# In every group the last feature block of the second tile pair goes into VectorE's running sum

### Which function is being tuned?

```python
def _L0_rec_ref(inputs, f0, f1, f2):
    x0 = inputs                       # (512, 39, 16)
    xk = inputs
    outs = []
    for W in [f0, f1, f2]:            # (39*39, 128), (128*39, 128), (128*39, 128)
        b, f, d = x0.shape
        g = xk.shape[1]
        z = jnp.einsum('bfd,bgd->bfgd', x0, xk).reshape(b, f * g, d)
        cur = jnp.einsum('bpd,pm->bmd', z, W)
        outs.append(cur)
        xk = cur
    return jnp.sum(jnp.concatenate(outs, axis=1), axis=-1)

h = jnp.concatenate([z, dense_ctx], axis=1)
h = jnp.maximum(h @ W_top1 + b_top1, 0.0)
h = jnp.maximum(h @ W_top2 + b_top2, 0.0)
y = h @ W_top3
```

### Which lines change?

In every group, block 9 (the last odd one) of the second tile pair is no longer scaled by ScalarE and added by GpSimd. VectorE multiplies and adds it into `xd` right after its own block 8 (`fma_extra`, 8 instructions of 128x128 per group), and TensorE's first odd units of the next group wait for these instead of for ScalarE. GpSimd leaves out the addition of that block for both tiles of the pair (two of 128x512 per group). The counts in the waits are adjusted. At the very end VectorE's own chain of additions is one shorter. The core of the diff:

```diff
+EXTRA = NF[-1] * 2
+def extra(G):
+    return True
+def fmas(G):
+    return FMAS * G + EXTRA * sum(extra(g) for g in range(G))
+def scaled_by(G):
+    return SCALED * G - PAIRS * sum(extra(g) for g in range(G))
+def added_by(G):
+    return ADDS * G - PAIRS * sum(extra(g) for g in range(G))
...
                     for step in range(6):
-                        alone = G == GROUPS - 1 and p == 1 and step >= 3
                         if step == 5 and p == 0 and G >= 2:
                             pool.wait_ge(x2_ready, G - 1)
-                        add(G, p, step, 0, alone and step > 3)
-                        if not alone:
-                            add(G, p, step, 1)
+                        if not (step == 3 and p == 1 and extra(G)):
+                            add(G, p, step, 0)
+                            if not (G == GROUPS - 1 and p == 1 and step > 3):
+                                add(G, p, step, 1)
...
                     old_new_g(G, s, 0)
-                    scale(G, s, 0)
-                    scale(G, s, 1)
+                    if not (s == SLOTS - 1 and extra(G)):
+                        scale(G, s, 0)
+                        scale(G, s, 1)
                     old_new_g(G, s, 1)
...
+            def fma_extra(G, i, tt):
+                s, j, tile = SLOTS - 1, BLOCKS - 1, 2 + tt
+                f = FOFF[j] + i
+                if i == 0:
+                    dve.wait_ge(y_ready, UNITS * G + 4 * s + 2 + tt + 1)
+                before = FMAS + 2 * (i - 1) + tt + 1 if i else fma_count(s, NF[j - 1] - 1, tt)
+                dve.wait_ge(fma_done, fmas(G) + before)
+                acc = xd[:, G % GPC, tile, :]
+                nc.vector.scalar_tensor_tensor(out=acc, in0=l2_ps[:, 2 + tt, i * M:(i + 1) * M],
+                                               scalar=e_bd[:, G // GPC % 2, TPG * (G % GPC) + tile, f:f + 1], in1=acc,
+                                               op0=ALU.mult, op1=ALU.add).then_inc(fma_done, 1)
...
                     for i, tt in fma_order(s):
                         fma(G, s, i, tt)
+                    if s == SLOTS - 1 and extra(G):
+                        for i in range(NF[-1]):
+                            for tt in range(2):
+                                fma_extra(G, i, tt)
                     if ahead and 1 <= s <= KT:
                         keep_pair_lo(G + 1, s - 1)
...
-            dve.wait_ge(act_scaled, SCALED * GROUPS)
-            dve.wait_ge(pool_added, ADDS * n + ADDS - 6)
-            s3, s4 = scaled[:, 7, :], scaled[:, 9, :]
-            nc.vector.tensor_tensor(s3, s3, s4, ALU.add).then_inc(last_added, 1)
+            dve.wait_ge(act_scaled, scaled_by(GROUPS))
+            dve.wait_ge(pool_added, added_by(n) + ADDS - 6)
+            s3 = scaled[:, 7, :]
+            nc.vector.tensor_tensor(s3[:, 0:2 * M], s3[:, 0:2 * M], s3[:, 2 * M:4 * M], ALU.add).then_inc(last_added, 1)
...
                 if G > 0 or u >= 4:
                     if j % 2 == 0:
...
+                    elif u < 4 and extra(G - 1):
+                        pe.wait_ge(fma_done, fmas(G) - 1 + tt)
                     else:
-                        pe.wait_ge(act_scaled, SCALED * G + 10 * p + j - 2 + tt)
+                        pe.wait_ge(act_scaled, scaled_by(G) + 10 * p + j - 2 + tt)
```

More of the change, by code:

```diff
@@ L285, in load_e @@
             if c >= 2:
-                queue.wait_ge(fma_done, FMAS * GPC * (c - 1))
-                queue.wait_ge(act_scaled, SCALED * GPC * (c - 1))
+                queue.wait_ge(fma_done, fmas(GPC * (c - 1)))
+                queue.wait_ge(act_scaled, scaled_by(GPC * (c - 1)))
             queue.dma_start(e_bd[:, c % 2], e_dram[c % 2].rearrange("(q p) f -> p q f", p=P)).then_inc(e_in, 16)
@@ L426, in _, with add @@
                 gather(1, f)
[L428 to L432, removed]
+            def add(G, p, step, tt):
+                late = p == 1 and extra(G) and step > 3
+                n = 12 * p + 2 * (step - late) + tt
+                if G == GROUPS - 1 and p == 1 and step > 3:
+                    n = 12 * p + 6 + 2 * (step - 4)
                 if step < 4:
-                    pool.wait_ge(act_scaled, SCALED * G + 10 * p + 2 * (step + 1) + tt + 1)
+                    pool.wait_ge(act_scaled, scaled_by(G) + 10 * p + 2 * (step + 1) + tt + 1)
                 if step > 0:
-                    pool.wait_ge(pool_added, ADDS * G + n - 1)
+                    pool.wait_ge(pool_added, added_by(G) + n - 1)
                 s = [scaled[:, 2 * ja + tt, :] for ja in range(5)]
@@ L509, in scale @@
                     free = (0, 1, 2, 5, 3)[ja]
-                    act.wait_ge(pool_added, ADDS * G + 12 * (p - 1) + 2 * free + tt + 1)
+                    if p == 1:
+                        act.wait_ge(pool_added, added_by(G) + 2 * free + tt + 1)
+                    elif not extra(G - 1):
+                        act.wait_ge(pool_added, added_by(G - 1) + 12 + 2 * free + tt + 1)
+                    elif ja < 4:
+                        act.wait_ge(pool_added, added_by(G - 1) + 12 + 2 * (free - (free > 3)) + tt + 1)
                 e = e_bd[:, G // GPC % 2, TPG * (G % GPC) + tile, :]
@@ L722, in fma @@
                     before = fma_count(s, i - 1, tt) if i else fma_count(s - 1, NF[j - 2] - 1, tt)
-                    dve.wait_ge(fma_done, FMAS * G + before)
+                    dve.wait_ge(fma_done, fmas(G) + before)
                     nc.vector.scalar_tensor_tensor(out=acc, in0=y, scalar=e_col, in1=acc, op0=ALU.mult,
                                                    op1=ALU.add).then_inc(fma_done, 1)
+            def fma_extra(G, i, tt):
[4 more added lines that the diff above has]
+                before = FMAS + 2 * (i - 1) + tt + 1 if i else fma_count(s, NF[j - 1] - 1, tt)
+                dve.wait_ge(fma_done, fmas(G) + before)
+                acc = xd[:, G % GPC, tile, :]
+                nc.vector.scalar_tensor_tensor(out=acc, in0=l2_ps[:, 2 + tt, i * M:(i + 1) * M],
+                                               scalar=e_bd[:, G // GPC % 2, TPG * (G % GPC) + tile, f:f + 1], in1=acc,
+                                               op0=ALU.mult, op1=ALU.add).then_inc(fma_done, 1)
             def join_last(p):
                 n = GROUPS - 1
-                dve.wait_ge(fma_done, FMAS * n + FMAS // 2 * (p + 1))
-                dve.wait_ge(pool_added, ADDS * n + (ADDS // 2 if p == 0 else ADDS - 3))
+                dve.wait_ge(fma_done, fmas(n) + (FMAS // 2 if p == 0 else FMAS + EXTRA))
+                dve.wait_ge(pool_added, added_by(n) + (ADDS // 2 if p == 0 else ADDS - 4))
                 nc.vector.tensor_tensor(xd[:, n % GPC, 2 * p:2 * p + 2], xd[:, n % GPC, 2 * p:2 * p + 2],
@@ L735, in join_x2 @@
             def join_x2(G):
-                dve.wait_ge(fma_done, FMAS * (G + 1))
-                dve.wait_ge(pool_added, ADDS * (G + 1))
+                dve.wait_ge(fma_done, fmas(G + 1))
+                dve.wait_ge(pool_added, added_by(G + 1))
                 nc.vector.tensor_tensor(xd[:, G % GPC], xd[:, G % GPC], xp[:, G % 2], ALU.add).then_inc(x2_ready, 1)
@@ L799, in _ @@
             end, n = CHUNKS - 1, GROUPS - 1
-            dve.wait_ge(act_scaled, SCALED * GROUPS)
-            dve.wait_ge(pool_added, ADDS * n + ADDS - 6)
-            s3, s4 = scaled[:, 7, :], scaled[:, 9, :]
-            nc.vector.tensor_tensor(s3, s3, s4, ALU.add).then_inc(last_added, 1)
+            dve.wait_ge(act_scaled, scaled_by(GROUPS))
+            dve.wait_ge(pool_added, added_by(n) + ADDS - 6)
+            s3 = scaled[:, 7, :]
+            nc.vector.tensor_tensor(s3[:, 0:2 * M], s3[:, 0:2 * M], s3[:, 2 * M:4 * M], ALU.add).then_inc(last_added, 1)
             dve.wait_ge(last_added, 1)
-            nc.vector.tensor_tensor(s3[:, 0:2 * M], s3[:, 0:2 * M], s3[:, 2 * M:4 * M], ALU.add).then_inc(last_added, 1)
+            nc.vector.tensor_tensor(xp[:, n % 2, 3, :], s3[:, 0:M], s3[:, M:2 * M], ALU.add).then_inc(last_added, 1)
             dve.wait_ge(last_added, 2)
-            nc.vector.tensor_tensor(xp[:, n % 2, 3, :], s3[:, 0:M], s3[:, M:2 * M], ALU.add).then_inc(last_added, 1)
-            dve.wait_ge(last_added, 3)
             join_last(1)
@@ L839, in layer2 @@
                         before = u // 4 - 1 if u >= 4 else SLOTS - 1
-                        pe.wait_ge(fma_done, FMAS * (G if u >= 4 else G - 1) +
+                        pe.wait_ge(fma_done, fmas(G if u >= 4 else G - 1) +
                                    fma_count(before, NF[2 * (before % 5)] - 1, tt))
+                    elif u < 4 and extra(G - 1):
+                        pe.wait_ge(fma_done, fmas(G) - 1 + tt)
                     else:
-                        pe.wait_ge(act_scaled, SCALED * G + 10 * p + j - 2 + tt)
+                        pe.wait_ge(act_scaled, scaled_by(G) + 10 * p + j - 2 + tt)
                 cols = slice((2 * p + tt) * P, (2 * p + tt + 1) * P)
```

### What does the profiler show before the change?

The page is one execution under the profiler, slowest core; times in us unless marked ns, Lnnn a source line. Parts: engine busy times, 40 slices in busy tenths (PEclk is TensorE's granted clock), DMA queues, the critical chain, the costliest instruction groups (busy, mean ns, idle before and its releaser), DMA issues.

```text
span 698.2 us, 11270 instructions
## 1 busy us (share of the span) xinstructions
PE 648.6 (93%) x2967; PEld 515.0 (74%) x2967; DVE 562.6 (81%) x1538; ACT 483.5 (69%) x1530; POOL 538.8 (77%) x523
## 2 busy tenths in 40 slices
PE   5449999879999999999999999999999999999977
PEld 4317877667777878887777878887777888887757
DVE  5928999989889898878889898878889898877440
ACT  3506878749887767668887866668887767666750
POOL 6878999949989997978789997975577665657450
PEclk9669999979999999999999999999999999999999
DMA  8297632244212222045212322045211222000000
GB/s 275 59 216 239 193 98 64 25 120 110 65 46 82 62 78 61 4 78 162 72 46 72 73 78 60 5 71 151 86 45 65 74 76 61 0 2 0 1 2 0
DMA packets 70663, 53.70 MB, mean 77 GB/s; under 512 B 55043, under 2 KB 57204, under 8 KB 70262
## 3 DMA queue, kind: packets, MB, share of 16 engines
q1 hardware_dynamic: 58214, 50.84, 25.2%
q0 software_dynamic: 4320, 1.11, 1.7%
q10 hardware_dynamic: 8064, 1.02, 1.0%
HBM read 49.67 MB, written 3.28 MB: 76 GB/s over the span
## 4 chain that ended last, share of the span: by engine, by line
PE 73%; DVE 11%; POOL 6%; issue 4%; DMA 3%; ACT 2%; SPq 1%; DVEq 0%; POOLq 0%
PE l_ps L848 17%; PE l_ps L850 16%; PE l_ps L849 16%; DVE xd L724 6%; PE l_ps L869 5%; PE l_ps L861 4%; POOL scaled L440 3%; PE l_ps L826 2%; PE l_ps L828 2%; PE l_ps L827 2%; DVE xd L739 2%; POOL e_next L414 2%; PE l_ps L952 1%; DMA w<-in_small 1%; ACT scaled L513 1%
## 5 line engine op out<-in xcount | busy, mean ns | idle before, releaser
L513 ACT ACTIVATE scaled<-l_ps,e_bd 128x128 f32<-128x128 f32 x1280 | 347.6, 384 | 108.5 <-PE l_ps L850 105.5
L724 DVE SCALAR_TENSOR_TENSOR xd<-l_ps,e_bd,xd 128x128 f32<-128x128 f32 x1152 | 331.1, 344 | 74.9 <-PE l_ps L850 69.2
L440 POOL TENSOR_TENSOR scaled<-scaled 128x512 f32<-128x512 f32 x192 | 247.0, 1309 | 92.0 <-ACT scaled L513 91.0
L848 PE MATMUL l_ps<-w1h,x1h 128*128 128x512 f32 (+1 forms) x640 | 281.9, 441 | 14.5 <-DVE xd L724 12.9
L850 PE MATMUL l_ps<-w1h,x1l 128*128 128x512 f32 (+1 forms) x640 | 251.0, 392 | 0.0
L849 PE MATMUL l_ps<-w1l,x1h 128*128 128x512 f32 (+1 forms) x640 | 250.5, 391 | 0.0
L848 PEld LDWEIGHTS l_ps<-w1h,x1h 128*128 128x128 f32 x640 | 121.7, 190 | 54.3 <-DVE xd L724 23.3
L414 POOL DMA_INDIRECT e_next<-in_tbl,idx_all x135 | 134.1, 993 | 28.3 <-issue 15.5
L850 PEld LDWEIGHTS l_ps<-w1h,x1l 128*128 128x128 f32 x640 | 121.0, 189 | 26.2
L849 PEld LDWEIGHTS l_ps<-w1l,x1h 128*128 128x128 f32 x640 | 122.0, 191 | 21.2
L442 POOL TENSOR_TENSOR scaled<-scaled 128x512 f32<-128x512 f32 x63 | 79.9, 1291 | 14.8 <-ACT scaled L513 14.5
(11 more groups left out here) (83 smaller groups left out, 409.7 us busy)
## 6 DMA issues: line engine op xcount, KB each, us to landing
shifted<-et_dram SPq DMA_DIRECT2D x48, 468.0 KB
base<-et_dram SPq DMA_DIRECT2D x16, 234.0 KB
base<-et_dram SPq DMA_DIRECT2D x92, 40.0 KB
shifted<-et_dram SPq DMA_DIRECT2D x92, 40.0 KB
gs<-in_f SPq DMA_DIRECT2D x1, 2496.0 KB
w<-in_f SPq DMA_DIRECT2D x1, 2496.0 KB, 9.6
e_next<-in_tbl,idx_all POOLq DMA_INDIRECT x135
shifted<-et_dram SPq DMA_DIRECT2D x48, 44.0 KB
```

The lines of the kernel that those rows point to most:

```text
L440: nc.gpsimd.tensor_tensor(s[step + 1], s[step], s[step + 1], ALU.add).then_inc(pool_added, 1)
L513: last = nc.scalar.activation(scaled[:, 2 * ja + tt, i * M:(i + 1) * M], l2_ps[:, 2 + tt, i * M:(i + 1) * M], ACT.Copy, scale=e[:, FOFF[j] ...
L724: nc.vector.scalar_tensor_tensor(out=acc, in0=y, scalar=e_col, in1=acc, op0=ALU.mult, op1=ALU.add).then_inc(fma_done, 1)
L848: nc.tensor.matmul(y, xh, w1h[:, rows], start=True, stop=False)
```

### How long did it take before?

| | |
|---|---|
| time, median of 3 | 701.43 us (701.07 to 703.35) |
| time of the profiled execution | 700.0 us |
| its span | 698.2 us |
| PE busy | 648.6 us (93%) |
| DVE (VectorE) busy | 562.6 us (81%) |
| ACT (ScalarE) busy | 483.5 us (69%) |
| POOL (GpSimd) busy | 538.8 us (77%) |

### Faster or slower?

New time over old: 1.0286, so slower.

The changed kernel takes 722.3 us (720.62 to 724.0) against 702.2 us before (both medians of four): ratio 1.0286, 95% interval 1.0249 to 1.0323. It is 20 us slower; the forecast was 711 us with a range up to 720 us.

The account below looks back on a forecast made before the run. TensorE was taken to set the pace in later groups, VectorE close behind. Terms: 701.4 + 21 (boundaries) - 8.5 (join and clock) - 3 (gather groups) + 0.3 (tail) = 711 us, range 700 to 720.

Parts of the forecast that it names:

- The price of a boundary: At each group's end, eight more VectorE multiply-adds delay slot 0: about 1.3 us, up to 2.4 where VectorE is late; 20 to 22 us.
- The wait for the odd banks: At the next group's start TensorE wants the odd banks at 555.49; the seventh extra multiply-add ends at 555.7: 0.2 us wait.
- What GpSimd's relief gives back: GpSimd's two fewer additions per group were to return 8.5 us at one join and its clock, 3 us in gather groups.
- this join and the clock behind it: Join at 134.73: two groups' relief, 5.2 us of additions, nearly removes its wait and the clock holds; 8 to 9 us back.
- shorter waits for GpSimd in the groups with gathers: In the groups with gathers, VectorE's waits for GpSimd were to shrink, giving about 3 us back.
- The tail: At the kernel's end, eight multiply-adds in a row against ScalarE's parallel scaling, less one addition: 0.3 us more.
- The way named as strongest to the other side: Gather groups: GpSimd's lateness causes most VectorE lag, 2.6 us per group returns, slack hides boundaries; 696 us; faster overall 0.13.

### Why was the prediction wrong?

**The main cause of the 20 us is VectorE's eight extra multiply-adds ahead of the next group's first slot.** They take 2.07 us per group. Added alone to the kernel before, into a scratch tile and with the work of ScalarE and GpSimd and all waits of TensorE kept, they made it 27.0 us slower (728.3 us against 701.3). Taken out of the changed kernel, with TensorE's waits for them, they made it 29.4 us faster (692.95 against 722.3). The relief of ScalarE and GpSimd gave 8.4 us back without the extra work (701.3 to 692.95) and 6.0 us beside it (728.3 to 722.3). The forecast had 21 us for the extra work and 11.5 us for the relief, and missed on both in the same direction.

**The price of a boundary: right in mechanism, too small in sum.** The forecast went through one boundary: the extra work ends 2.4 us later, the reduction and slot 0 follow (a slot is two feature blocks of one pair of tiles), and TensorE stands at the first even bank of slot 1, which VectorE has not yet read, for 1.3 us where VectorE had idle time and for up to 2.4 us where it had none. The stops are there, in the chain too. Groups 13 and 14 grew by 1.2 us each, and group 12, ahead of which VectorE ran without a pause, by 2.1 us. What was too small is how often VectorE is late: 21 us for fifteen boundaries is little more than fifteen times 1.3, and in the changed kernel TensorE stood twice at nine of the fifteen boundaries, 0.72 to 0.90 us for an odd bank and then 0.66 to 0.88 us in slot 1, and only at six of them for 0.65 or 0.66 us in slot 1 alone. The wait for the odd banks, put at 0.2 us for a boundary where VectorE had idle time, only takes over a part of the one stop where VectorE is late: in group 12 of the kernel with the work added and the old waits kept, TensorE stood 1.86 us in slot 1 instead of 0.72 and 0.88. Put at 20 to 22 us, the groups differ by 24.9 us between the changed kernel and the one with the block left out. That the clock differed between the two adds little to this sum: it cost the changed kernel some 1.6 us more in group 0 and 1.5 us more in group 1, and the other kernel some 1.6 us more in each of groups 4 and 8.

**What GpSimd's relief gives back: this step failed.** The join is VectorE's addition of GpSimd's sum `xp` to its own `xd`, once in each group for the group before it. The forecast read the join that took 6.98 us as a wait for GpSimd's unfinished sum, and from that took two sums: 8.5 us for this join and the clock behind it, and 3 us for shorter waits for GpSimd in the groups with gathers. The trace of before refutes the reading: the sum was finished at 130.03 and the join began at 134.73. It then stood until the end of a row of six GpSimd additions, 133.67 to 141.10. With one gather moved, so that this row was cut, and with no work taken from any engine, the join took 1.04 us and group 2 took 33.13 us instead of 41.55, the clock in it going from 0.88 to 1.00. The join reads two tiles in SBUF, and so do the additions. The Trainium skill, "SBUF — State Buffer", section "Who interferes with whom", says that a VectorE instruction with two SBUF inputs contends with a GpSimd instruction that reads SBUF, and that the order of issue decides which of them is held up. The trace agrees that they hold each other up, and shows more: the join waited through six additions, not one.

By that mechanism the relief is no gain in itself; it only shifts where the join falls among the additions. In group 2, with the block left out, the join took 1.31 us and the group lost 8.1 us: the size forecast, for another reason. With VectorE's extra work added and GpSimd not relieved at all, the join of group 2 took 1.32 us just as well, and the group lost 4.8 us in spite of the extra work. In groups 4 and 8 the shift that came with the block left out moved the join from the middle of a pair of additions to its start, about 1.74 to 2.98 us, and in group 1 it went from 1.49 to 2.94 us; in groups 5 and 9 it went the other way, about 3.0 to 1.53. The groups other than 2 grew by 2.3 us in sum, although group 0 gained 1.6 us by its clock, where 3 us had been booked as a gain. That is a miss of 5.3 us. In the changed kernel the stop behind the join of group 1 also came with a clock of 0.96, some 1.5 us of that group's 5.1.

**The tail.** Put at +0.3 us, and the stretch behind group 14 is 0.3 us longer; that agreement is luck. Up to the last join it is 0.9 us shorter, with one addition fewer ahead of the join and another of 128x256 in 0.41 us instead of 0.83, and behind the join 1.2 us longer, at a clock of 0.91 over the last 38 us against 0.96. The same code took 63.92 us there instead of 65.29 in the changed kernel with one gather moved, and 66.30 instead of 64.99 in the kernel before with it moved.

**The sum.** In the profiled executions the boundaries cost 24.9 us instead of 21, group 2 gave 8.1 instead of 8.5, the other groups lost 2.3 instead of gaining 3, the tail cost 0.3. The rest is 1.2 us in the stretch ahead of group 0, which varied between 53.05 and 56.60 us among the six profiled kernels, with the kernel before at the low end; no run shows it to be an effect of the change. The way named as strongest to the other side, GpSimd's lateness behind most of VectorE's lag, had the same wrong reading in it: at every one of the fifteen joins of the kernel before, GpSimd's sum was ready 4.7 to 10.6 us earlier; VectorE waited for its turn, not for a result.

**What stays open.** Which stop of TensorE is followed by a lower clock was not settled: in the changed kernel a stop of 2.43 us in group 1 was followed by 0.91 over 20 us, and one of 2.46 us in group 4 by 1.00, while with the work added alone one of 1.86 us was followed by 0.83 over 10 us. So single groups can't be priced better than to about 1.5 us where a stop lies in them. Nor was it settled when the join gets its turn. In the kernel before it went between two additions without a gap in groups 6, 10 and 12 to 14, and in group 2 it waited through six.

### What carries over to other kernels?

Before work is moved onto an engine that is 81% busy, look at the one place where it goes: work at a group boundary of a kernel whose engines run in step is paid in full where the receiving engine has no idle time, here 2.05 us in group 12 for 2.07 us of work, and to more than half where it has some, 1.2 us in group 13. Count how many of the boundaries are of which kind before you multiply. Relieving an engine that mostly waits changed seven of the fifteen groups by less than 0.1 us here, and gave others a gain or a loss by where the join fell. And where a short instruction shows a long busy time, ask first whether its operands were ready; if they were, look at what the neighbour on the same memory did in that time. Here moving one gather by one step was worth 5.8 us (701.33 to 695.58), and the change that was studied had hidden much the same gain inside a loss: with that gather moved in it too, it took 722.4 us, no less than the 722.3 without.

### What did the runs show of the hardware?

- VectorE's 128x512 addition of two SBUF tiles (the join) took 0.68 us where it had the first turn. It took 1.0 to 1.8 us where it waited for the end of one of GpSimd's additions of the same size, 2.77 to 3.01 us where a pair had begun 0.1 to 0.3 us before and it waited for both, and 6.98 us beside six without a gap. It always ended about 0.6 us after the addition that it waited for. The profile books all of it as busy time of VectorE.
- The eight extra multiply-adds, with one input in PSUM and one in SBUF, took 2.15 or 2.16 us in every group, whatever GpSimd did.
- The turn went both ways: where a join and an addition of GpSimd began together (335.30 us, kernel before), the join took 0.68 us and the addition 1.82 instead of 1.28. But with the work added alone, joins that began 0.2 to 0.3 us ahead of a pair, while GpSimd was ending a gather, waited through the whole pair all the same (3.31 to 3.36 us).
- In the kernel before TensorE stood idle for 6.45 us, up to 143.58. Over 140 to 150 us its granted clock was 0.53, that is nearly all of it at 1.2 GHz instead of 2.4, and matmuls started 0.43 us apart until 149.3, and 0.23 us apart behind that. Group 2 took 8.4 us less once its join was 5.9 us shorter.
